# A merged stage with its residual and normalisation each one slot later, the norms on ScalarE and a row sum on GpSimd

**Trace summary.** The page is one execution under the profiler, slowest core; times in us unless marked ns, Lnnn a source line. Parts: engine busy times, 40 slices in busy tenths (PEclk is TensorE's granted clock), DMA queues, the critical chain, the costliest instruction groups (busy, mean ns, idle before and its releaser), DMA issues. The chain is left out here.

```text
span 1738.1 us, 32136 instructions
## 1 busy us (share of the span) xinstructions
PE 1499.2 (86%) x12045; PEld 989.3 (57%) x12106; DVE 1000.5 (58%) x2692; ACT 717.3 (41%) x1875; POOL 608.2 (35%) x718
## 2 busy tenths in 40 slices
PE   5989999999859999979999677988978684499998
PEld 3545555555535666668988545656656563255554
DVE  5677777777546222223323256566776645588886
ACT  4656776677542222212222122333322221156665
POOL 2244434443340777614434431134424444100000
PEclk9999999999979999989999878988888655599999
DMA  4101010100014101022222122433232310011111
GB/s 164 58 28 30 20 38 27 31 20 14 14 39 192 48 15 51 13 67 83 68 63 84 30 85 85 131 104 100 83 99 88 100 58 13 31 37 37 38 37 31
DMA packets 114874, 102.14 MB, mean 59 GB/s; under 512 B 21608, under 2 KB 89620, under 8 KB 114720
## 3 DMA queue, kind: packets, MB, share of 16 engines
q1 hardware_dynamic: 108064, 89.49, 16.8%
q0 software_dynamic: 6656, 10.61, 1.9%
HBM read 58.18 MB, written 45.04 MB: 59 GB/s over the span
## 5 line engine op out<-in xcount | busy, mean ns | idle before, releaser
L741 PE MATMUL quad<-whhT,hT 128*128 128x384 f32 x384 | 155.5, 529 | 0.0
L888 POOL DMA_INDIRECT dispatched<-x2R,scatterR x128 | 125.0, 977 | 42.8 <-issue 41.1
L2138 ACT ACTIVATE relu<-quad 128x512 bf16<-128x512 f32 x192 | 110.9, 593 | 64.9 <-PE quad L2243 32.3
L1529 POOL TENSOR_TENSOR fac<-ms,minus_half 128x32 f32<-128x32 f32 x16 | 86.9, 5434 | 135.1 <-DVE ms L1815 135.1
L993 DVE TENSOR_TENSOR hidden<-quad,silu 128x512 f32<-128x512 f32 x80 | 55.3, 692 | 134.5 <-ACT silu L902 134.2
L1171 DVE TENSOR_TENSOR ehid<-quad,esilu 128x512 f32<-128x512 f32 x80 | 55.3, 692 | 127.5 <-ACT esilu L1144 127.5
L1120 POOL DMA_INDIRECT choice_out<-eout,home x80 | 80.7, 1008 | 133.2 <-DVE eout L1162 121.0
L902 ACT ACTIVATE silu<-quad 128x512 f32<-128x512 f32 x80 | 47.8, 597 | 174.1 <-PE quad L1035 174.1
L1144 ACT ACTIVATE esilu<-quad 128x512 f32<-128x512 f32 x80 | 47.8, 597 | 163.7 <-PE quad L1196 163.7
L1024 PEld LDWEIGHTS pair_s<-shared_w,hidden 128*128 128x128 f32 x640 | 82.7, 191 | 41.8 <-issue 27.0
L294 POOL TENSOR_SCALAR rs<-sq_sum 128x4 f32<-128x4 f32 x48 | 12.8, 266 | 251.2 <-ACT squares L389 251.2
(11 more groups left out here) (323 smaller groups left out, 3514.9 us busy)
## 6 DMA issues: line engine op xcount, KB each, us to landing
choice_out<-clear SPq DMA_DIRECT2D x16, 512.0 KB, 11.4
gb<-choice_out SPq DMA_DIRECT2D x16, 512.0 KB, 3.8
dispatched<-x2TR SPq DMA_DIRECT2D x13, 400.0 KB, 4.6
xg<-dispatched SPq DMA_DIRECT2D x40, 130.0 KB, 2.2
pin<-in_ctx_dram SPq DMA_DIRECT2D x64, 64.0 KB, 2.4
xin<-in_x_dram SPq DMA_DIRECT2D x16, 256.0 KB, 2.8
xres<-in_x_dram SPq DMA_DIRECT2D x16, 256.0 KB, 2.8
ct<-in_ctx_dram SPq DMA_DIRECT2D x16, 256.0 KB, 3.2
```

Of the source, the lines that this page charges most:

```text
L741: nc.tensor.matmul(gates[:, j, P:4 * P], turned[:, j * P:(j + 1) * P], whhT[:], start=False, stop=False, skip_group_check=True)
L888: nc.gpsimd.indirect_dma_start(out=dispatched, out_offset=bass.IndirectOffsetOnAxis(ap=scatterR[:, k, t:t + 1], axis=0), in_=x2R[:, t, :], ...
L1529: nc.gpsimd.tensor_tensor(fac[:].rearrange("p (j h) -> p j h", h=NH), ms[:].rearrange("p (j h) -> p j h", h=NH), minus_half[:, 0:NH].unsqu ...
L2138: nc.scalar.activation(relu[k % 2][:], hid_bank[at % 2][:], ACT.Relu).then_inc(E_["relu"], 1)
```

**Old kernel.**

- time, median of 3: 1741.97 us
- the profiled execution's own time: 1739.86 us
- span of the profile: 1738.1 us
- mean granted clock of TensorE: 0.906 of full speed
- busy: TensorE, VectorE, ScalarE, GpSimd: 1499.2, 1000.5, 717.3, 608.2 us
- the merged stage: about 1000 to 1490 us of the span
- in it: power for the head norm, GpSimd L1529, x16: 5.434 us each

**Computes.**

```python
x = x + _L0_xattn_ref(_layernorm(x), ctx, ...)        # slots, three GRU steps
x = x + _L0_ffn_ref(_layernorm(x), ...)               # x2, see below
x = x + _L1_xattn_ref(_layernorm(x), ctx, ctx, ...)   # mLSTM, 8 heads of 16
x = x + _L1_ffn_ref(_layernorm(x), ...)               # 8 experts, the best 2, and a shared one

# _L0_ffn_ref: shared = silu(x @ sg) * (x @ su) @ sd; plus the 2 best of 8 experts per token
# _L1_xattn_ref, per head:
log_fg = log_sigmoid(x @ fgate_kernel + bias); ig = x @ igate_kernel + bias
log_D = cumsum differences of log_fg + ig.T, causal
C = (q @ k.T / sqrt(16)) * exp(log_D - max_log_D)
h = C / (maximum(abs(C.sum(-1)), exp(-max_log_D)) + 1e-6) @ v
h = h * rsqrt(mean(h * h, -1) + 1e-6)
# _L1_ffn_ref begins with scores = sigmoid(x @ gate_w.T) and the choice of two experts
```

**Patch.** In the first stage of shared units, the weights' loads are split: the first 256 columns of the gate and up weights come first under a semaphore of their own, and TensorE begins on them. The last down product of a chunk goes behind the first gate and up product of the next, and its addition goes behind the second unit of the next chunk. In the merged stage:

- the addition that makes x3 moves from VectorE to GpSimd;
- the two norms (`queries`, `expert_normed`) move from VectorE to ScalarE, as activations with scale and bias; GpSimd works out the bias in two small operations more each;
- head norm and residual are parted: `denominators` at s-8 (SUMMED), `residual` and `x4_stats` at s-9 (ADDED) in two places of the slot, the expert norm at s-10, the gates at s-11, so 27 slots in place of 26, and `us` has three buffers;
- the transpose of the expert rows stands earlier on TensorE, and TensorE waits for the summed gate weights only before the first use of them.

The groups of the parts stay at four chunks. The core of the diff:

```diff
-                sp.dma_start(sg, ins["L0_ffn_sg"]).then_inc(s_sw, 16)
-                sp.dma_start(su, ins["L0_ffn_su"]).then_inc(s_sw, 16)
-                sp.dma_start(sd, ins["L0_ffn_sd"].rearrange("(j p) d -> p j d", p=P)).then_inc(s_sw, 16)
+                FIRST = 2 * P
+                sp.dma_start(sg[:, 0:FIRST], ins["L0_ffn_sg"][:, 0:FIRST]).then_inc(s_sw[0], 16)
+                sp.dma_start(su[:, 0:FIRST], ins["L0_ffn_su"][:, 0:FIRST]).then_inc(s_sw[0], 16)
+                sp.dma_start(sd, ins["L0_ffn_sd"].rearrange("(j p) d -> p j d", p=P)).then_inc(s_sw[1], 16)
+                sp.dma_start(sg[:, FIRST:], ins["L0_ffn_sg"][:, FIRST:]).then_inc(s_sw[1], 16)
+                sp.dma_start(su[:, FIRST:], ins["L0_ffn_su"][:, FIRST:]).then_inc(s_sw[1], 16)
...
+                            if first and JS * b + j == 1:
+                                pe.wait_ge(s_sw[1], 48)
                             if j >= 1:
-                                down(j - 1)
-                        down(JS - 1)
-
-                pe.wait_ge(s_sw, 48)
+                                down(c, b, j - 1)
+                            elif c > 0:
+                                down(c - 1, 1 - b, JS - 1)
+                        if c == FIRST_SHARED - 1:
+                            down(c, b, JS - 1)
+
+                pe.wait_ge(s_sw[0], 32)
...
-        TURNED, ARGUED, VALUED, ADDED, NORMED, GATED, TAIL, ROUTED = 1, 6, 7, 8, 9, 10, 5, 13
+        TURNED = 1
+        TAIL = TURNED + QC
+        ARGUED, VALUED, SUMMED, ADDED, NORMED, GATED = (TAIL + 1 + k for k in range(6))
+        ROUTED = GATED + RC - 1
...
-                def both_choices(c):
+                def x3(c):
                     pool.wait_ge(d_gb[c % 2], 16 * (c // 2) + 16)
                     g = gb[c % 2]
                     nc.gpsimd.tensor_tensor(g[:, 0, :], g[:, 0, :], g[:, 1, :], ALU.add).then_inc(s_both, 1)
+                    pool.wait_ge(s_both, c + 1)
+                    wait(pool, s_add, c - FIRST_SHARED + 1)
+                    x1c = x1R[:, c * CT:(c + 1) * CT, :].rearrange("p j d -> p (j d)")
+                    nc.gpsimd.tensor_tensor(x1c, x1c, g[:, 0, :], ALU.add).then_inc(s_x3, 1)
...
                     nc.gpsimd.tensor_tensor(drs[c % 2][:], dvar[c % 2][:], minus_half[:, 0:CT], ALU.pow).then_inc(s_rstd, 1)
+                    pool.wait_ge(s_rstd, c + 1)
+                    nc.gpsimd.tensor_tensor(dsh[c % 2][:], dmv[c % 2][:, :, 0], drs[c % 2][:], ALU.mult).then_inc(s_dsm, 1)
+                    pool.wait_ge(s_dsm, c + 1)
+                    nc.gpsimd.tensor_scalar(dsh[c % 2][:], dsh[c % 2][:], -1.0, None, ALU.mult).then_inc(s_dsh, 1)
...
+                def queries_normed(c):
+                    act.wait_ge(s_dsh, c + 1)
+                    if c >= 1:
+                        act.wait_ge(s_fill, filled("q", c - 1))
+                    for j in range(CT):
+                        last = nc.scalar.activation(qn[:, j, :], x1R[:, c * CT + j, :], ACT.Identity, bias=dsh[c % 2][:, j:j + 1],
+                                                    scale=drs[c % 2][:, j:j + 1])
+                    last.then_inc(s_qn, 1)
...
# ScalarE, each slot
                     gate_tanh(unit(s, -1))
+                    if some(turned):
+                        queries_normed(turned)
                     gate_tanh(unit(s, 0))
...
                     if some(turned):
                         ctx_out(turned)
+                    if some(normed):
+                        expert_normed(normed)
                     gate_tanh(unit(s, 1))
...
# VectorE, each slot
                     gated_up(unit(s, -1))
-                    if some(turned):
-                        queries(turned)
-                    if some(normed):
-                        expert_normed(normed)
                     gated_up(unit(s, 0))
                     if some(valued):
                         weighted(valued, 1)
...
+                    if some(added):
+                        residual(added)
                     shared_added(down_unit(s, 0))
                     gated_up(unit(s, 1))
                     if some(new):
                         weighted(new, 0)
...
+                    if some(summed):
+                        denominators(summed)
                     shared_added(down_unit(s, 1))
-                    if some(added):
-                        denominators(added)
                     gated_up(unit(s, 2))
                     if some(turned):
                         gate_biases(turned)
                     if some(added):
-                        residual(added)
+                        x4_stats(added)
                     shared_added(down_unit(s, 2))
                     if some(s):
-                        x3(s)
+                        x3_stats(s)
```

More of the change, by code:

```diff
@@ L845, in program @@
         s_mask = sem("mask_ready"); s_rank = sem("ranks_in_expert"); s_idx = sem("rows_addressed")
-        s_exp = sem("ratio_ready"); s_scat = lasting_sem("rows_dispatched"); s_sw = sem("shared_weights_loaded")
+        s_exp = sem("ratio_ready"); s_scat = lasting_sem("rows_dispatched"); s_sw = [sem(f"shared_weights_loaded{k}") for k in range(2)]
         s_gu = sem("gate_up_multiplied"); s_silu = sem("gate_activated"); s_hid = sem("hidden_ready")
@@ L986, in _, with out_added @@
                 nc.vector.memset(credit[:, 1:2], 0.0).then_inc(s_add, 2)
+                def out_added(c):
+                    x1c = x1R[:, c * CT:(c + 1) * CT, :].rearrange("p j d -> p (j d)")
+                    v.wait_ge(s_down, c + 1)
+                    nc.vector.tensor_tensor(x1c, down_bank[c % 2][:], x1c, ALU.add).then_inc(s_add, 1)
                 def shared(i, first):
@@ L994, in shared @@
                                                     ALU.mult).then_inc(s_hid, 1)
+                            if j == 1 and c > 0:
+                                out_added(c - 1)
                             if first:
                                 routing(JS * b + j)
-                        x1c = x1R[:, bass.ds(c * CT, CT), :].rearrange("p j d -> p (j d)")
-                        v.wait_ge(s_down, 2 * i + b + 1)
-                        nc.vector.tensor_tensor(x1c, down_bank[b][:], x1c, ALU.add).then_inc(s_add, 1)
+                        if c == FIRST_SHARED - 1:
+                            out_added(c)
                 shared(0, True)
@@ L1240, in program @@
         xeT_d = nc.dram_tensor("expert_rows_turned", [CHUNKS, P, W], F32).ap()
[L1241 to L1244, removed]
+        QC, RC = TAIL_CHUNKS, CHUNKS // 4
+        GROUPS_G, QT, RT = CHUNKS // QC, QC * CT, RC * CT
+        ROWS = QT * NH
+        g_parts_d = nc.dram_tensor("g_parts", [3, GROUPS_G, ROWS, P], BF16).ap()
+        m_parts_d = nc.dram_tensor("m_parts", [2, 3, GROUPS_G, ROWS, 64], BF16).ap()
         partsR = sb("partsR", [P, TILES, 3 * NE], BF16)
@@ L1273, in program @@
         keysT = two("keysT", [P, W]); cv = two("cv", [P, CT, D]); vaug = two("vaug", [P, CT, NH, HD + 1])
-        us = two("us", [P, TH, HD + 1]); usq = two("usq", [P, TH, HD])
+        us = [sb(f"us{k}", [P, TH, HD + 1]) for k in range(3)]; usq = two("usq", [P, TH, HD])
         au = sb("au", [P, TH]); den = sb("den", [P, TH]); ms = sb("ms", [P, TH]); fac = sb("fac", [P, TH])
         attn_out = sb("attn_out", [P, TH, HD])
-        x4s = sb("x4s", [P, CT, 6]); emv = two("emv", [P, CT, 2]); evar = two("evar", [P, CT]); ers = two("ers", [P, CT])
+        x4s = sb("x4s", [P, CT, 6]); emv = two("emv", [P, CT, 2]); evar = two("evar", [P, CT]); ers = two("ers", [P, CT]); esh = two("esh", [P, CT])
         xen = sb("xen", [P, CT, D])
-        sc = sb("sc", [P, QT, NE]); bi = sb("bi", [P, QT, NE]); ehit = sb("ehit", [P, QT, NE])
-        eoh = [sb(f"eoh{k}", [P, QT, NE]) for k in range(2)]; etop = sb("etop", [P, QT]); erk = sb("erk", [P, QT])
+        sc = sb("sc", [P, RT, NE]); bi = sb("bi", [P, RT, NE]); ehit = sb("ehit", [P, RT, NE])
+        eoh = [sb(f"eoh{k}", [P, RT, NE]) for k in range(2)]; etop = sb("etop", [P, RT]); erk = sb("erk", [P, RT])
         gate_one, up_one, down_one, turn_one = bank_r, bank_hn, bank_xn, bank_z
@@ L1326, in down_unit, with group @@
             return m if 0 <= m < UNITS else -1
-        def quarter(s, lag):
-            q, rest = divmod(s - lag, QC)
-            return q if rest == 0 and 0 <= q < QUARTERS else -1
+        def group(s, lag, size=QC):
+            q, rest = divmod(s - lag, size)
+            return q if rest == 0 and 0 <= q < CHUNKS // size else -1
         FILLS = []
@@ L1335, in program @@
             FILLS += [("egates", s - GATED)] if some(s - GATED) else []
-            FILLS += [("rows", quarter(s, TAIL))] if quarter(s, TAIL) >= 0 else []
-            FILLS += [(k, s - TURNED) for k in ("ctx", "q", "gates") if some(s - TURNED)]
-            FILLS += [("cm", quarter(s, TAIL))] if quarter(s, TAIL) >= 0 else []
+            FILLS += [("rows", group(s, TAIL))] if group(s, TAIL) >= 0 else []
```

(92 more changed lines are left out.)

69 lines of the change are left out of this document (38 added, 31 removed).

**Predicted.** In the merged stage VectorE and TensorE were taken to hold each other up, with TensorE's work as the floor of a slot. Terms -28 -20 +4 +6 -8 = -46 us gave 1696 us, range 1668 to 1724.

**Effect.** The kernel now needs 2.6% less time.

The kernel after takes 1689.91 us, the median of four runs (1689.21 to 1699.45), against 1737.97 us for the kernel before in the same rounds: a ratio of 0.9739, 95% interval 0.9687 to 0.9792. That is 48 us less. The forecast was 1696 us.

What follows compares the result with a forecast made beforehand.

Steps and rivals of the forecast that it cites:

- The wait for the power: Merged stage: VectorE's wait for GpSimd's power, 56.6 us in 15 slots, nearly 3.8 us a slot, is removed from its order.
- The first shared stage would give 8 us: First shared stage: half of the 8.8 us weight wait and some chunk-end stalls go, until GpSimd's scatter sets the end; 8 saved.
- Slots 1 to 8 would be 6 us longer: Merged stage, slots 1 to 8: ScalarE waits for the shift; its norm and tanh precede VectorE, 0.8 us longer, 6 in all.
- Slots 9 to 15 would be 28 us shorter: Merged stage: over 6 us a slot leave VectorE, TensorE floors a slot near 18 us; 4 us a slot taken, 28 in all.
- The rest would be 16 us shorter: Later slots: 4 us saved in five slots, 20, nothing in the last, a dependency chain; one slot more costs 4.
- ScalarE and GpSimd have room for what VectorE hands over: Merged stage: ScalarE and GpSimd have room for the norms and the addition of x3 taken from VectorE; no separate size.
- The strongest way to the other side: ScalarE's shift wait delays tanh and gate product 3 us in 16 slots, halved clock keeps later slots long, extra slot paid: near 1762.

**Why the prediction was right, and where its terms were off.**

**The main cause.** VectorE waited in every slot that has one for GpSimd's power of 5.4 us (the head norm's reciprocal root), 58.1 us in 16 slots, because the residual that needs it stood in the same slot. With the residual one slot later nothing of this wait was left when that was the only edit, and 14.1 us in the whole change. With the residual alone put one slot later the kernel took 1695.12 us against 1734.66 us (ratio 0.9764). With the order untouched and the power replaced by an operation of 0.296 us it took 1695.37 us against 1737.88 us (ratio 0.9744). With the whole change but the residual back in its slot it took 1721.25 us, 31 us over the changed kernel. The first of these keeps the power's length and the second keeps the order, so neither a freer GpSimd nor a better order is needed for the gain. The Trainium skill, "PSUM — Partial Sum Buffer", section "Engine vs sequencer instructions", states that the queues of ScalarE, VectorE and GpSimd are strict FIFO. The trace agrees: before the change VectorE stood idle for 5.54 us up to 1397.30 us, until the power was there, with the rest of its slot behind the waiting instruction.

**The sum and the side were right.** Forecast were 1696 us in a range of 1668 to 1724, with 0.88 for faster by over 1%; measured were 1689.91 us, 2.6% faster. The wait for the power was named first among what would leave VectorE, and that holds. The sizes of the terms hold only in part. By the marks of the two profiles:

- *The first shared stage would give 8 us.* It gives more: with that change alone the ratio was 0.9925 (0.9893 to 0.9956), 13 us, and the experts began 13.6 us earlier (11.6 us in the changed kernel). The step that failed was that GpSimd's scatter would soon set the end of the stage. TensorE's last product starts at 742.4 us before and 730.3 us after, and the last scatter at 734.8 and 729.0 us: the scatter moves forward too (its first piece starts at 567.1 and 561.3 us), as VectorE works out its addresses between the same units of the shared expert, so TensorE is still last. Of the 12.1 us of TensorE, 4.7 us are the earlier start (the first `hidden` starts at 526.6 and 521.9 us; the wait for weights was 8.8 and is 4.1 us). The rest goes with fewer stalls at the ends of chunks: TensorE's down products waited 5.7 us and their weight loads, which overlap them, 14.6 us for `hidden` before, 0.5 and 2.8 us after. The two parts were not measured apart.
- *Slots 1 to 8 would be 6 us longer, because ScalarE, with the norms on it, waits for the shift (the bias that GpSimd works out) ahead of a tanh.* The wait is there: VectorE waited for the tanh 96.1 us in the stage, 39.1 us before. But these slots are 4.0 us shorter (128.8 and 124.8 us), and with the norms back on VectorE they took 131.3 us. A likely reason, not shown, is that what the norm adds to the chain at the slot's edge it takes from VectorE in the same place.
- *Slots 9 to 15 would be 28 us shorter.* Slots 8 to 15 are 13.0 us shorter (184.0 to 171.0 us). The forecast counted over 6 us a slot off VectorE, norms and sum included, and took 4 us of it as gain. But the norms brought nothing (see the bullet on ScalarE's and GpSimd's room), and the floor was set too low: from a stretch of 50 us, in which TensorE was busy 36.85 us, it was put at 18 us a slot of 24. Over all seven slots TensorE was busy 153.62 us, 21.9 us a slot of 26.3, so 4 us less a slot would have meant TensorE busy 98% of the time. It came to 24.4 us a slot and 91% (156.19 of 171.0 us); with the residual alone later to 23.8 us and 93%.
- *The rest would be 16 us shorter, 20 less 4 for the extra slot.* It is 16.9 us shorter (177.8 to 160.9 us).
- *ScalarE and GpSimd have room for what VectorE hands over.* As a share of time they have, but handing it over brought nothing. With only the first stage's change and the residual later the kernel took 1679.85 us, ratio 0.9666 (0.9636 to 0.9696), 10 us less than with the whole change. The norms are not what costs: with them put back on VectorE the kernel took 1691.47 us, ratio 0.9748 (0.9715 to 0.9781), as long as the changed kernel. What remains is the sum x3 of a chunk on GpSimd, and the transpose of the expert rows placed earlier on TensorE with its copy on ScalarE; none was tried alone, so which of them costs the 10 us stays open. One candidate is in the trace: in slot 15 GpSimd waits 18.0 us for VectorE to add the last shared product before it can add x3, and the power of that slot stands behind it. That power starts 34.1 us after the one before it, against 26.8 us with only the first stage's change and the residual later.
- *The strongest way to the other side: ScalarE holds up the tanh by 3 us in each of 16 slots, near 1762 us.* Its terms don't give that number: 48 us and 4 us for the extra slot on 1741.97 us are 1794 us, or 1758 us with the 28 and 8 us of the two terms above taken off. The mechanism is there at about that size, 57.0 us more of VectorE's waiting for the tanh in the stage (96.1 less 39.1). It didn't cost that time: with the norms back on VectorE that wait is 51.1 us, and the kernel took as long.

The errors cancel: in the two profiles the first stage brought 3.6 us more than forecast and slots 1 to 8 brought 10 us more, slots 9 to 15 brought 15 us less. That the sum came within about 6 us is in good part luck. That the time fell by 2 to 3% is not: the wait that was named for the largest terms was the right one.

**What to carry to other kernels.**

When an engine idles for another's result within one step of a pipeline, put the consumer one step later and pay with a buffer and a longer end: here 41 us for a third buffer of 128x544 and one slot. Before that, try making the awaited operation short, with its own computation left out; here it told the size of the gain without any new order (44 us). Moving work off the engine that waited is a different change: once the wait was gone, VectorE was busy 103.90 us in slots 8 to 15 with norms and sum moved off it and 124.47 us without, and the kernel with the fuller VectorE was the faster one.

**What the runs showed of the hardware.**

- The stage of the experts, whose instructions no edit touches, took 222.6 to 223.6 us in five of the eight profiles and 226.4 to 227.2 us in three, in no order that goes with an edit. So 4 us between two single profiles needn't be an effect of a change, and the cause of this difference is open; 3.1 of the 49.3 us between the two spans are this.
- The norm on ScalarE takes 0.477 to 0.493 us an operation of 128x128, against 0.339 us on VectorE; four of them follow each other in 1.64 us, so they overlap and cost 0.41 us each in a row. The forecast had 0.40 us, which is right for a row of them. The Trainium skill, "ScalarE: Activation LUTs", section "What ACT_TABLE_LOAD costs", states for a tile of N columns 186 ns + 0.833·N ns with immediate scale and bias, and some 93 ns more for each operand that is a pointer to a column. An estimate by that page for N = 128 and two pointers is 0.479 us, which agrees with the medians here, 0.478 us for the queries' norm and 0.482 us for the experts'.
- GpSimd's power goes by the size of the tile, but not in proportion: 5.43 us for 32 columns and 1.01 us for 4, where a multiplication of 32 columns took 0.296 us.
- The granted clock of TensorE in the slots without shared units stayed near the lower of its two levels, 1.2 of 2.4 GHz (0.59 of full speed before, 0.61 after, 0.60 with the residual alone later), although TensorE's busy share rose from 62% to 70% and 74%. The clock gave nothing back there.
